# Seven PSUM banks instead of four for the output groups of a tanh-weight matmul on eight cores

## What was changed

Groups 0 to 7 use the four banks ps_acc as before. From group 8 on the groups go round seven banks: the two of the transposes, the bank of the warm-up matmuls, and the four ps_acc. TensorE waits for no eviction before groups 8 to 10, and for that of group g-7 from group 11 on. The rings outs and rb keep four buffers.

```diff
+    PB7 = [ps_tr[0], ps_tr[1], ps_wu, ps_acc[0], ps_acc[1], ps_acc[2], ps_acc[3]]
+
+    def bank(g):
+        return ps_acc[g % 4] if g < 8 else PB7[(g - 8) % 7]
...
             vector.scalar_tensor_tensor(outs[g % 4][:, :], rbb[g % 4][:, :],
-                                        s1a[:, t:t + 1], ps_acc[g % 4][:, :],
+                                        s1a[:, t:t + 1], bank(g)[:, :],
                                         ALU.mult, ALU.add)
...
-            if g >= 4:
+            if g >= 11:
+                tensor.wait_ge(s_ev, g - 6)
+            elif 8 <= g <= 10:
+                pass
+            elif g >= 4:
                 tensor.wait_ge(s_ev, g - 3)
...
-                mm = tensor.matmul(ps_acc[g % 4][:, :],
+                mm = tensor.matmul(bank(g)[:, :],
```

## The computation

```python
def attn(x):                       # b = 1
    q = transpose(x, (2, 0, 1))
    prob = softmax(einsum('lnc,lmc->lnm', q, q) / scale, axis=-1)   # 1x1
    return x + transpose(einsum('lnm,lmc->lnc', prob, q), (1, 2, 0))

def ffn(x, weight, bias, kk, aa):
    w_b = aa * tanh(kk * weight)                  # 4096 x 4096
    return einsum('bsi,oi->bso', x, w_b) + bias

x = x + attn(layernorm(x))                        # x: 1 x 8192 x 4096, f32
x = x + ffn(layernorm(x), weight, bias, kk, aa)
```

## Baseline

| | before |
|---|---|
| time, median of 2 runs | 644.75 us (643.56 to 645.93) |
| profiled execution | 640.53 us |
| its span on the slowest core (core 4) | 639.0 us (cores: 613.5 to 639.0 us) |
| mean granted clock of TensorE, core 4 | 0.880 |
| TensorE busy | 500.3 us, 78% |
| of that the groups' matmuls (2048) | 467.4 us |
| ScalarE, tanh of the weights (128) | 147.0 us |
| VectorE, eviction (L148 and L152, 64 each) | 47.8 and 31.5 us |
| DMA traffic | 134.72 MB, 211 GB/s over the span |
| chain that ended last | DMA 55%, PE 19%, ACT 9%, DVE 6% |

### Profiler output for the unedited kernel

How to read it: one execution, slowest core, us unless ns; L and a number is a source line. 1 busy time by engine, 2 the same in 40 slices (tenths; PEclk the granted TensorE clock), 3 DMA queues, 4 the chain that set the end, 5 groups by cost and what they waited for, 6 DMA issues and landing times.

```text
span 639.0 us, 7145 instructions; the slowest of 8 cores (613.5 to 639.0 us)
## 1 busy us (share of the span) xinstructions
PE 500.3 (78%) x2379; PEld 229.5 (36%) x2379; DVE 160.4 (25%) x392; ACT 200.8 (31%) x209; POOL 70.3 (11%) x93
## 2 busy tenths in 40 slices
PE   3035688703989999999899629993999679999993
PEld 3021344302434444444344314441444234444441
DVE  0861167018831203110230003200230032012121
ACT  0256778604443620162017410342016202610000
POOL 0000002000011202020110101020112011202111
PEclk9555688855979999999999959998899979999997
DMA  7959985994545899899999998799979999988642
GB/s 208 304 182 281 306 282 171 156 357 177 129 99 149 240 191 235 224 261 200 223 206 303 205 230 189 197 232 217 216 157 244 184 256 206 256 231 215 148 93 73
DMA packets 47699, 134.72 MB, mean 211 GB/s; under 512 B 5680, under 2 KB 5680, under 8 KB 46640
## 3 DMA queue, kind: packets, MB, share of 16 engines
q10 hardware_dynamic: 14832, 54.01, 30.7%
q0 software_dynamic: 12816, 29.89, 28.2%
q1 hardware_dynamic: 20016, 50.37, 24.0%
HBM read 117.47 MB, written 16.78 MB: 210 GB/s over the span
## 4 chain that ended last, share of the span: by engine, by line
DMA 55%; PE 19%; ACT 9%; DVE 6%; issue 4%; ACTq 2%; POOL 2%; DVEq 1%; SPq 1%; POOLq 0%
DMA outs<-biasrow 21%; PE ps_acc L323 18%; DMA wring<-w2d 14%; DMA rb<-x 14%; ACT wp L240 7%; DMA xs<-x 5%; DVE stats L160 2%; PE ps_tr L300 2%; ACT h2T L257 2%; ACTq L231 1%; POOL outs L354 1%; DVE outs L148 1%; DVE outs L152 1%; ACTq L243 1%; POOL wring L342 0%
## 5 line engine op out<-in xcount | busy, mean ns | idle before, releaser
L323 PE MATMUL ps_acc<-wp,h2T 128*128 128x512 bf16 x2048 | 467.4, 392 | 58.1 <-DVE outs L152 41.0
L323 PEld LDWEIGHTS ps_acc<-wp,h2T 128*128 128x128 bf16 x2048 | 204.6, 100 | 317.5 <-issue 91.6
L240 ACT ACTIVATE wp<-wring,kk_sb 128x1024 bf16<-128x1024 f32 x128 | 147.0, 1148 | 287.7 <-DMA wring<-w2d 223.4
L148 DVE SCALAR_TENSOR_TENSOR outs<-rb,s1a,ps_acc 128x512 f32<-128x512 f32 x64 | 47.8, 746 | 373.3 <-DMA rb<-x 292.9
L354 POOL DMA_DIRECT2D outs<-biasrow x64 | 56.4, 1061 | 337.3 <-DVE outs L152 335.5
L300 PE MATMUL ps_tr<-ident_sb,h2b 128*128 128x128 bf16 x256 | 27.8, 252 | 42.3 <-DVE h2b L210 27.5
L160 DVE BATCH_NORM_STATS2 stats<-xs 128x6 f32<-128x512 f32 x64 | 38.7, 678 | 49.3 <-DMA xs<-x 49.3
L342 POOL DMA_DIRECT2D wring<-w2d x25 | 15.5, 618 | 223.7 <-ACT wp L240 202.0
L257 ACT CAST h2T<-ps_tr 128x512 bf16<-128x512 f32 x64 | 34.6, 584 | 14.1 <-PE ps_tr L300 11.7
L300 PEld LDWEIGHTS ps_tr<-ident_sb,h2b 128*128 128x128 bf16 x256 | 18.8, 110 | 52.4 <-issue 50.3
L152 DVE TENSOR_SCALAR outs<-outs,b1a 128x512 f32<-128x512 f32 x64 | 31.5, 492 | 5.3 <-issue 0.4
(11 more groups left out here) (22 smaller groups left out, 28.9 us busy)
## 6 DMA issues: line engine op xcount, KB each, us to landing
wring<-w2d ACTq DMA_DIRECT2D x103, 512.0 KB, 7.7
xs<-x SPq DMA_DIRECT2D x8, 2048.0 KB, 11.9
rb<-x SPq DMA_DIRECT2D x64, 256.0 KB, 9.8
outs<-biasrow POOLq DMA_DIRECT2D x64, 256.0 KB, 9.8
y<-outs SPq DMA_DIRECT2D x64, 256.0 KB, 7.4
wring<-w2d POOLq DMA_DIRECT2D x25, 512.0 KB, 6.8
ident_sb<-ident SPq DMA_DIRECT2D x1, 32.0 KB, 2.4
kk_sb<-kk SPq DMA_DIRECT2D x1, 0.5 KB, 2.0
```

The lines of the kernel that those rows point to most:

```text
L148: vector.scalar_tensor_tensor(outs[g % 4][:, :], rbb[g % 4][:, :], s1a[:, t:t + 1], ps_acc[g % 4][:, :], ALU.mult, ALU.add)
L240: scalar.activation(wp[ot % 2][:, jop * WPC:(jop + 1) * WPC], wr[:, sl * WPC:(sl + 1) * WPC], AF.Tanh, bias=0.0, scale=kk[:, :]).then_inc( ...
L323: mm = tensor.matmul(ps_acc[g % 4][:, :], h2T[:, t * D + ic * 128: t * D + (ic + 1) * 128], wp[ot % 2][:, ic * 512:(ic + 1) * 512], start= ...
```

## Forecast, written ahead of the run

The prediction took a loop of waits without TensorE to bound the middle, about 70 us per eight groups. At the end 20.8 us, capped to 9.7, less some 2, took 8 to 9 us off 644.75: 636 us, range 625 to 646.

## On the chip

Change in run time: -1.8%.

| | before | after |
|---|---|---|
| median time | 643.09 us (10 runs) | 632.59 us (11 runs) |
| ratio after/before | | 0.9816 (95%: 0.9771 to 0.986) |
| the same kernels again, on another chip | 642.81 us (19 runs) | 637.67 us (10 runs) |
| ratio there | | 0.9902 (95%: 0.9862 to 0.9943) |
| profiled execution, of which its slowest core | 640.53 us, 639.0 us | 628.93 us, 627.4 us |

The change makes the kernel faster by 1.0 to 1.8%, 5 to 10.5 us. Why the two chips differ stays open; their two intervals do not touch. The ratios come from undisturbed executions alone, the medians from all; so the two need not match to the last digit.

The account below looks back on a forecast made before the run.

Parts of the forecast that it names:

- this loop: Middle of the kernel: a chain of waits without TensorE keeps the period at about 70 us for eight groups.
- The waits for evictions: TensorE on the slowest core: 41.0 us in six waits, said not to set the pace in the middle.
- Cashed once, at the end: End of the kernel: the three extra banks gain only there, three groups or 20.8 us before any cap.
- Capped by the last tile's tanh: Last output tile: its last tanh, starting at 567.7 us, limits the gain to 9.7 us; TensorE ends at 619 us.
- another term: Stretch after the new wait for tanh: matmuls at the lower clock, 273 ns against 217 ns, cost some 2 us.
- the sum: End of the kernel: 20.8 us of run-ahead, capped to 9.7 us, less some 2 us, gives 8 to 9 us.
- three groups more of run-ahead: TensorE from its restart by 520 us to 629 us: seven banks put it 3 x 6.93 = 20.8 us further.
- The other side: Last two tiles: many short tanh waits, lower clock, residual loads meeting evictions in bursts; about 658 us; slower by over 2%: 0.08.

## Looking back

### Why the prediction was right

**The main cause.** More banks let TensorE finish the groups ahead of the last output tile while the tile's last weights are still on their way. So it ended 52.3 us after the last tanh in the mean of the eight cores, where it had ended 60.2 us after it before; the last tanh itself came no earlier (555.1 us in the mean in both executions). With the four-bank wait put back for the last eight groups alone the ratio to before was 0.9953 and TensorE ended 61.5 us after the last tanh; with the run-ahead allowed for the last sixteen groups alone it was 0.9861 and 52.1 us.

**Why nothing comes earlier.** In the middle TensorE does not set the pace. GpSimd issues weight loads of the next output tile in the same order as the bias additions, and each such load waits for a tanh. So a loop runs without TensorE: weight load, tanh, bias addition, load of the residual's x, eviction, and the next weight load, 68.2 us for eight groups before and 67.5 us after, while their matmuls take 55.4 us. The prediction had this loop, and said that none of its steps uses an accumulator; more exactly, the eviction reads a full one, but no step waits for a free one. With the loop cut by letting ScalarE issue all weight loads, and the four banks kept, the kernel took 0.9345 of its time before; with the loop cut and seven banks 0.9298. These two ratios rest on two executions each, and which half of the cut pays was not tested.

**The waits for evictions are not the gain.** The prediction said that the 41.0 us which TensorE waited for evictions on the slowest core would not come off the time. Right: over the eight cores 30.4 us of waiting for evictions went and 23.9 us of waiting for tanh came in their place.

**Cashed once, at the end.** The prediction said so; the two runs with half the change each show it, but for at most 0.8%: with the last tile held back the interval still reached from 0.9916 to 0.999. What makes up that rest stays open; it did not arise at the end, where TensorE had gained nothing in that run.

**Capped by the last tile's tanh.** The prediction said that TensorE would end at the end of the last tanh plus about 1.7 us plus seven groups of 6.93 us, 619 us instead of 628.8 us on core 4. The cap shows on all eight cores: TensorE ended 51.7 to 53.3 us after the last tanh, against 50.2 us forecast. On the slowest core after, the last tanh ended at 564.95 us and TensorE at 617.2 us. Most of the difference is the restart: on that core eight matmuls took 3.57 us where 1.73 us is full speed. The forecast had 2 us for it, in another term.

**The size.** Forecast 8 to 9 us, 1.3%; measured 10.5 us on one chip and 5.1 us on another, 1.8 and 1.0%. The two chips differ by more than the forecast is off from either. The part that the sum is about, the end, came out as forecast: 9.7 us less some 2 us for the restart is 7.7 us (the forecast took slightly more, 8 to 9), and 7.9 us was measured in the mean of the cores. But how late the last tanh comes varies by more than that: its mean over the cores was 555 to 565 us in five profiled executions of kernels that still have the loop. So that the slowest core's time also came out near the forecast is in part luck.

**How many banks.** The sum began with three groups more of run-ahead, 20.8 us, and cut them to 9.7 us by the last tanh. By that cap one group more should already bring 6.93 us, most of it. So it was: with a run-ahead of five instead of seven the ratio was 0.9914 beside 0.9902 on the same chip, and TensorE ended 54.7 us after the last tanh instead of 52.2 us.

**The other side.** That many short waits for tanh would keep the clock low and cost 14 us did not happen. On the slowest core, after a wait of 12.6 us, the loss was 1.8 us, and TensorE's mean clock was 0.888 to 0.902 against 0.880 to 0.904 over the cores.

### What to carry to other kernels

Before you give an engine more buffers, follow the chain of waits round one period and see whether the engine is on it at all; if it is not, expect run-ahead to be cashed only where the loop ends, and up to the next wait behind it. Work out there what the first further buffer brings and what the next ones can still add: here the first brought 5.5 of about 8 us. And where one queue issues both loads that wait for a consumer and transfers that wait for a producer, each can hold the other up: taking the two apart was worth 6.5% here, with no buffer more. To compare runs whose times scatter by more than the effect, measure between two events that the change should bring closer, on every core.

### What the runs showed of the hardware

A DMA share of 0.95 did not mean that the transfers set the pace: with the same bytes in all, and all weight loads issued by ScalarE, core 3 went from 231 to 239 GB/s in the stretch 200 to 500 us with seven banks, at a share of 0.97, and the kernel was 6.5 (four banks) to 7% (seven) faster. With four banks that core stood at 232 GB/s and 0.98. A single load took longer for that: weight loads issued by ScalarE landed in 9.4 us (median, 200 to 500 us, core 3) before and in 17.8 us with ScalarE issuing those of all five slots (seven banks). The Trainium skill, "Trainium Kernel Development and Optimization", section "Key Constraints", says that issuing DMAs from several engines only saves the sequencer's issue time, as all run on the same 16 DMA engines. Here the choice of the issuing engine decided much more, through what stood behind its waits.
